# Sorted expert rows loaded by the expert block, and fewer projection jobs ahead of the first attention unit, in a two-layer MoE decoder on one core

**Profile.** The page is one execution under the profiler, slowest core; times in us unless marked ns, Lnnn a source line. Parts: engine busy times, 40 slices in busy tenths (PEclk is TensorE's granted clock), DMA queues, the critical chain, the costliest instruction groups (busy, mean ns, idle before and its releaser), DMA issues. The chain is left out here.

```text
span 1335.5 us, 22419 instructions
## 1 busy us (share of the span) xinstructions
PE 1096.7 (82%) x6440; PEld 761.7 (57%) x6440; DVE 691.8 (52%) x2472; ACT 630.2 (47%) x1801; POOL 415.4 (31%) x610
## 2 busy tenths in 40 slices
PE   3579898994199990799948999999993499999994
PEld 1468788883066550244336777777772266666662
DVE  5799987762034435788634647455542023333223
ACT  5145546461055320698836676676762133222221
POOL 4274455542100232333245344344342100000032
PEclk9989999997599995599968999999997699999998
DMA  9970000041442113411000000000023601222013
GB/s 315 286 185 1 1 17 1 17 189 36 137 202 95 52 62 112 186 61 59 13 0 1 1 2 17 1 11 8 2 111 134 255 2 71 119 101 90 13 48 126
DMA packets 44713, 104.88 MB, mean 79 GB/s; under 512 B 3456, under 2 KB 38080, under 8 KB 41920
## 3 DMA queue, kind: packets, MB, share of 16 engines
q1 hardware_dynamic: 40864, 93.33, 20.3%
q0 software_dynamic: 3744, 10.24, 2.2%
HBM read 67.03 MB, written 32.33 MB: 74 GB/s over the span
## 5 line engine op out<-in xcount | busy, mean ns | idle before, releaser
L1341 PE MATMUL bank<-ring,e_xsT 128*128 x552 | 263.3, 600 | 1.3 <-ACT e_xsT L1382 1.0
L703 ACT ACTIVATE a_p<-a_p,a_nmax 128x128 f32<-128x128 f32 (+1 forms) x384 | 170.0, 444 | 152.6 <-DVE a_nmax L1057 152.3
L855 POOL TENSOR_TENSOR a_p<-a_p,a_rinv 128x256 f32<-128x256 f32 x192 | 155.6, 832 | 221.7 <-DVE a_rinv L1065 221.5
L1415 DVE TENSOR_TENSOR e_hid<-e_up,bank 128x256 f32<-128x256 f32 x138 | 58.0, 421 | 283.6 <-ACT e_up L1389 232.0
L1389 ACT ACTIVATE e_up<-bank 128x256 f32<-128x256 f32 x138 | 53.0, 384 | 267.9 <-PE bank L1341 267.8
L1315 POOL DMA_INDIRECT ys<-rows,e_home x46 | 44.2, 960 | 354.7 <-DVE rows L1424 354.1
L1341 PEld LDWEIGHTS bank<-ring,e_xsT 128*128 128x128 f32 x552 | 105.3, 192 | 77.4 <-issue 70.8
L538 PE MATMUL bank<-a_yb,whi_qkv 128*128 128x256 f32 x640 | 138.0, 312 | 9.7 <-POOL wlo L296 6.8
L1057 DVE CUSTOM_DVE_ANT_0 a_p<-bank,con 128x128 f32<-128x128 f32 (+1 forms) x384 | 115.7, 352 | 52.5 <-issue 52.0
L1360 PE MATMUL bank<-ring,e_hidT 128*128 x552 | 141.7, 380 | 0.0
L538 PEld LDWEIGHTS bank<-a_yb,whi_qkv 128*128 128x128 f32 x640 | 105.5, 199 | 34.7 <-issue 30.7
(11 more groups left out here) (195 smaller groups left out, 1985.7 us busy)
## 6 DMA issues: line engine op xcount, KB each, us to landing
ring<-wm SPq DMA_DIRECT2D x6, 6144.0 KB, 18.3
xs<-g_zero SPq DMA_DIRECT2D x2, 9252.0 KB, 64.9
wraw<-wa SPq DMA_DIRECT2D x10, 1024.0 KB, 11.7
rows<-xs SPq DMA_DIRECT2D x46, 128.5 KB, 2.0
k_rep<-ctx_rep SPq DMA_DIRECT2D x4, 1024.0 KB, 5.1
ring<-ys SPq DMA_DIRECT2D x16, 256.0 KB, 5.6
x_xslot<-x_xq SPq DMA_DIRECT2D x16, 256.0 KB, 2.6
keys<-k_part SPq DMA_DIRECT2D x4, 512.0 KB, 2.6
```

Source lines behind the costliest of these rows:

```text
L703: nc.scalar.activation(p, p, ACT.Exp, scale=-1.0, bias=nmax[u % 3][:, k:k + 1], accum_out=total[u % 3][:, k:k + 1]).then_inc(expd, 1)
L855: nc.gpsimd.tensor_tensor(p, p, r[:, :, k:k + 1].to_broadcast([P, 2, n]), ALU.mult).then_inc(p_ok, 1)
L1341: mm = nc.tensor.matmul(psH[s % 2][:], xsT[:, t, k, :], ring[:, bass.ds(w, 2 * CF)], start=(k == 0), stop=(k == KB - 1))
L1415: nc.vector.tensor_tensor(hid[s % 2], up[s % 2], psH[s % 2][:, CF:2 * CF], ALU.mult).then_inc(hid_ok, 1)
```

**Starting point.**

| what | value |
|---|---|
| time, median of 3 | 1337.82 us |
| profiled execution | 1338.05 us, span 1335.5 us, mean granted clock 0.915 |
| busy, share of the span | PE 82%, DVE 52%, ACT 47%, POOL 31% |
| largest idle times of PE by releaser | 39.4 us ahead of expert phase 0, 34.5 us ahead of expert phase 1 |
| row tile load, issue to landing | 2.0 us median, 46 of them, 128.5 KB each |
| weight chunk load | 6144 KB, 18.3 us |

**Computes.**

```python
x = x + graph_mix(ctx_512, layernorm(x))                # top-76 of 256 similarities per row
x = x + ffn0(layernorm(x))                              # 16 heads of 128, 4 KV heads, rope, SiLU experts, F = 512
x = x + cross_attention(layernorm(x), ctx_512)
x = x + ffn1(layernorm(x))                              # 32 heads of 64, 8 KV heads, ReLU experts, F = 1024

def ffn(h):                                             # both ffn blocks
    h = h + attention(rmsnorm(h) * n1, wq, wk, wv, wo)  # causal, softmax over 256 keys
    t = rmsnorm(h) * n2
    top2, w = top_k(t @ gate, 2)                        # of 8 experts
    return h + sum(w_e * ((act(t @ w1[e]) * (t @ w3[e])) @ w2[e]) for e in top2)
```

**Change tried.** The 23 row loads move from SyncE's program at the end of the front block to its program at the start of the expert block; the wait for the scatter moves with them, and the semaphore for `src` goes away, since the barrier now stands between. Key rounding inside expert phase 0 starts at step 12 instead of 6. In both attentions only the first key job and the first two queries of batch 0 stand ahead of unit 0; its other key and value jobs are put into units 0 to 4. The norm coefficients of batch 0 are computed on VectorE, with one GpSimd operation for both powers. In layer 1 VectorE makes the low parts of the three projection weight pieces (it made one), and GpSimd those of the two output pieces in units 1 and 2.

```diff
-LAYERS = [Layer(0, 16, 4, 512, True, ACT.Silu, 3, 3, 5, (6, 9), (7, 8)),
-          Layer(1, 32, 8, 1024, False, ACT.Relu, None, 3, 5, (7, 8, 9, 10), (11, 12))]
+    def due(self, job, c, n=0):
+        return self.first[job][n] if c == 0 else (c - 1) * self.units + self.later[job][n]
+# first = {"A": (-1,), "M": (-1,), "X": (-1,), "K": k0, "V": (0, 1)}; k0 is the tuple ahead of k_at
+LAYERS = [Layer(0, 16, 4, 512, True, ACT.Silu, 3, 3, 5, (-1, 2), (6, 9), (7, 8)),
+          Layer(1, 32, 8, 1024, False, ACT.Relu, None, 3, 5, (-1, 2, 3, 4), (7, 8, 9, 10), (11, 12))]
...
-    PICKS, EARLY = 2 * TS * ROUNDS, 6
+    PICKS, EARLY = 2 * TS * ROUNDS, 5
...
         @block.sync            # front phase
-            sp.wait_ge(src_ok, 1)
-            sp.wait_ge(sent, NB * 2 * TS * 16)
-            for t in range(NSLOT):
-                r = sp.value_load(g["src"][0:1, t:t + 1], min_val=0, max_val=(NXS - 1) * P)
-                sp.dma_start(g["rows"][:, t, :], g["xs_dram"][lay.n][bass.ds(r, P), :]).then_inc(g["row_in"][t], 16)
...
         def _(pe):             # front phase
             turn_rows(0)
-            for n in range(KU):
-                keys(0, n)
-            for t in range(TS):
-                value_rows(0, t)
+            keys(0, 0)
             queries(0)
             queries(1)
...
         def _(pool):           # front phase
-            coefficients(0)
-            if lay.n == 1:
-                for p in range(1, PIECE_O):
-                    split_low(nc, g, nc.gpsimd, 1, p)
-            for n in range(KU):
-                rope("K", 0, n)
+            pool.wait_ge(chain, 4)
+            nc.gpsimd.tensor_tensor(coef[:, 10:12, :], coef[:, 0:5:4, :],
+                                    con[:, C_HALF:C_HALF + 2 * TS].rearrange("p (n t) -> p n t", n=2), ALU.pow).then_inc(chain, 1)
+            rope("K", 0, 0)
...
-                if lay.n == 0 and u in (1, 2):
-                    split_low(nc, g, nc.gpsimd, 0, PIECE_Q + u - 1)
+                if u in (1, 2):
+                    split_low(nc, g, nc.gpsimd, lay.n, PIECE_Q + u - 1)
...
         def _(dve):            # front phase
+            def first_coefficients():
+                mean, var = mv[:, 0:TS, 0], mv[:, 0:TS, 1]
+                c = [coef[:, i, :] for i in range(12)]
+                dve.wait_ge(means, TS)
+                nc.vector.tensor_scalar(c[0], var, EPS, None, ALU.add).then_inc(chain, 1)
+                dve.wait_ge(chain, 1)
+                nc.vector.reciprocal(c[2], c[0]).then_inc(chain, 1)
+                dve.wait_ge(chain, 2)
+                nc.vector.tensor_tensor(c[3], c[2], var, ALU.mult).then_inc(chain, 1)
+                dve.wait_ge(chain, 3)
+                nc.vector.tensor_scalar(c[4], c[3], EPS, None, ALU.add).then_inc(chain, 1)
+                dve.wait_ge(chain, 5)
+                nc.vector.tensor_tensor(c[6], c[10], c[11], ALU.mult).then_inc(chain, 1)
...
             moments(0)
+            first_coefficients()
             if lay.n == 0:
-                rounds(1, 1, 4)
+                rounds(1, 1, 3)
             if lay.n == 1:
-                split_low(nc, g, nc.vector, 1, 0)
+                for p in range(PIECE_Q):
+                    split_low(nc, g, nc.vector, 1, p)
             features(0)
-            for n in range(KU):
-                take("K", 0, n)
+            take("K", 0, 0)
...
-    KEYS_AT = [6 + 4 * n for n in range(2 * NB)]
+    KEYS_AT = [12 + 4 * n for n in range(2 * NB)]
...
         @block.sync            # expert phase
+            first = [sp.value_load(g["src"][0:1, t:t + 1], min_val=0, max_val=(NXS - 1) * P) for t in range(2)]
+            sp.wait_ge(g["sent"][lay.n], NB * 2 * TS * 16)
+            for t in range(NSLOT):
+                r = first[t] if t < 2 else sp.value_load(g["src"][0:1, t:t + 1], min_val=0, max_val=(NXS - 1) * P)
+                sp.dma_start(acc[:, t, :], g["xs_dram"][lay.n][bass.ds(r, P), :]).then_inc(row_in[t], 16)
```

More of the change, by code:

```diff
@@ L59, with __init__ @@
 class Layer:
-    def __init__(self, n, heads, kv, f, rope, act, a_at, m_at, x_at, k_at, v_at):
+    def __init__(self, n, heads, kv, f, rope, act, a_at, m_at, x_at, k0, k_at, v_at):
         self.n, self.heads, self.kv, self.rope, self.act = n, heads, kv, rope, act
-        self.a_at, self.m_at, self.x_at, self.k_at, self.v_at = a_at, m_at, x_at, k_at, v_at
+        self.first = {"A": (-1,), "M": (-1,), "X": (-1,), "K": k0, "V": (0, 1)}
+        self.later = {"A": (a_at,), "M": (m_at,), "X": (x_at,), "K": k_at, "V": v_at}
         self.hd = QW // heads
@@ L244, in __init__ @@
             for c in range(NB):
-                at = t - (c - 1) * lay.units
-                if lay.a_at is not None and (t == -1 if c == 0 else at == lay.a_at):
+                if lay.n == 0 and t == lay.due("A", c):
                     self.place("A", c)
-                if t == -1 if c == 0 else at == lay.x_at:
+                if t == lay.due("X", c):
                     self.place("X", c)
                 for n in range(lay.kunits):
-                    if t == -1 if c == 0 else at == lay.k_at[n]:
+                    if t == lay.due("K", c, n):
                         self.place("K", c, n)
                 for n in range(TS):
-                    if t == -1 if c == 0 else at == lay.v_at[n]:
+                    if t == lay.due("V", c, n):
                         self.place("V", c, n)
@@ L315, in front_phase @@
     xr = scratch(f"{tag}_xr", [P, TS, D])
-    coef = scratch(f"{tag}_coef", [P, 10, TS])
+    coef = scratch(f"{tag}_coef", [P, 12, TS])
     yb = [[scratch(f"{tag}_yb{i}_{h}", [P, KB, S], F32R) for h in range(2)] for i in range(2)]
@@ L396, in front_phase @@
     tail = sem(f"{tag}_tail")
-    src_ok = sem(f"{tag}_src_ok")
     exp_ok = sem(f"{tag}_exp_ok")
@@ L640, in _ @@
                     queries(u + 2)
-                for c in range(1, NB):
-                    at = u - (c - 1) * U
-                    if at == lay.a_at:
+                for c in range(NB):
+                    if lay.n == 0 and u == lay.due("A", c):
                         turn_graph(c)
-                    if at == lay.x_at:
+                    if u == lay.due("X", c):
                         turn_rows(c)
                     for n in range(KU):
-                        if at == lay.k_at[n]:
+                        if u == lay.due("K", c, n):
                             keys(c, n)
                     for t in range(TS):
-                        if at == lay.v_at[t]:
+                        if u == lay.due("V", c, t):
                             value_rows(c, t)
@@ L788, in _ @@
                     exponents(u)
-                for c in range(1, NB):
-                    at = u - (c - 1) * U
-                    if lay.n == 0 and at == lay.a_at - 1:
+                for c in range(NB):
+                    if lay.n == 0 and c and u == lay.due("A", c) - 1:
                         blend(c)
-                    if at == lay.x_at - 1:
+                    if c and u == lay.due("X", c) - 1:
                         normalize(c)
-                    if at == lay.x_at:
+                    if u == lay.due("X", c):
                         features(c)
                     for t in range(TS):
-                        if at == lay.v_at[t]:
+                        if u == lay.due("V", c, t):
                             value_rows(c, t)
@@ L910, in _ @@
                     rope("Q", u + 2)
-                if lay.n == 0 and u in (1, 2):
-                    split_low(nc, g, nc.gpsimd, 0, PIECE_Q + u - 1)
-                for c in range(1, NB):
-                    at = u - (c - 1) * U
-                    if at == lay.m_at:
+                if u in (1, 2):
+                    split_low(nc, g, nc.gpsimd, lay.n, PIECE_Q + u - 1)
+                for c in range(NB):
+                    if c and u == lay.due("M", c):
                         coefficients(c)
                     for n in range(KU):
-                        if at == lay.k_at[n]:
+                        if u == lay.due("K", c, n):
                             rope("K", c, n)
@@ L999, in graph_rounds @@
                     if c == 1 and at in (0, 1):
-                        rounds(1, EARLY + 2 * at, EARLY + 2 * (at + 1))
+                        rounds(1, EARLY + 2 * at, EARLY + 2 * (at + 1) + at)
                     if c > 1 and -6 <= at < 2:
                         rounds(c, (at + 6) * ROUNDS // 8, (at + 7) * ROUNDS // 8)
-                    if at == lay.a_at - 1:
+                    if u == lay.due("A", c) - 1:
                         threshold(c)
@@ L1010, in moments @@
                     nc.vector.bn_aggr(mv[:, b * TS + t, :], g["stat"][:, b * TS + t, :]).then_inc(means, 1)
+            def first_coefficients():
[11 more added lines that the diff above has]
+                nc.vector.tensor_tensor(c[6], c[10], c[11], ALU.mult).then_inc(chain, 1)
+                nc.vector.tensor_copy(c[1], c[10]).then_inc(chain, 1)
```

(20 more changed lines are left out.)

**Effect.** The kernel now needs 4.2% less time.

The kernel after takes 1281.14 us, the median of 4 runs (1279.27 to 1282.14), against 1337.15 us before in the same comparison: a ratio of 0.958, with a 95% interval of 0.956 to 0.961. The profiled execution took 1280.61 us, its span is 1278.8 us.

A forecast was written before the change was run, and what follows sets the result against it. TensorE was taken to bound the kernel at each place touched. Gains of 24 and 22 us at the expert starts, 9 in front phase 1 and 2 in front phase 0 sum to 57: 1337.8 - 57 = 1281 us, range 1267 to 1295.

The forecast's parts named there:

- That the loads keep ahead of TensorE: Expert phases: a row load goes out every 1.1 us, a step takes TensorE some 3 us, so loading stays ahead.
- the rival: Expert block: loads sharing queues with compute go out only every 5 us, about 1373 us; chance of slower 0.02.
- The size at the expert starts: Start of both expert phases: barrier first, one load and its landing exposed; 24 us off layer 0, 22 off layer 1.
- The term of layer 0: Start of expert phase 0: row loads behind the barrier take 24 us off.
- Front phase 1: Layer 1's front phase: earlier low weight parts about 4.5 us, filling the pipeline's start about 4.5 more, 9 us in all.
- filling the start of the pipeline: Front phase 1: key and value jobs behind unit 0 use TensorE's idle 6.5 us; with unblocked first division, about 4.5 us.
- Front phase 0: Layer 0's front phase: the same filling meets a busy VectorE, so only 2 us are gained.
- a VectorE too busy to take more: Layer 0's front phase: VectorE, busy 35.54 of 38.00 us, takes a key job and selection round more; gain only 2 us.
- The two openings: Starts of both front phases: 9 us off layer 1 and 2 us off layer 0.

**Why the prediction was right.**

**The main cause.** TensorE had stood idle for 39.4 and 34.5 us ahead of the two expert phases while SyncE, in front of the barrier, issued 23 row loads one after another, 25.04 and 24.71 us or 1.1 us each. Behind the barrier the same loads run beside TensorE, and only the first one's landing is waited for. The kernel before with only the loads moved (and key rounding started later with them) took 1292.65 us against 1336.1 us, so this part is 43.5 of the 56 us. With 12 of the 23 loads put back ahead of the barrier the kernel after took 1301.87 us, 20.7 us more than 1281.14: 0.86 us for each of the 24 loads, where a load's issue takes 1.08 us. The difference is what fell away in exchange: behind the barrier TensorE then no longer waits for address reads and a landing (1.53 + 2.15 us in layer 0, 1.28 + 2.00 us in layer 1 of the kernel after). With all 23 back, and key rounding early again, it took 1326.36 us, 24.5 us more for another 22 loads, 1.11 us each.

**That the loads keep ahead of TensorE** was the condition for it, and the rival (5 us per load once they overlap with compute, 1373 us) was its opposite. With the loads moved and the openings as before, 23 of them took 24.69 us behind the barrier, where they had taken 25.04 us in front of it, while a step mostly takes TensorE 2 to 3 us; the median landing was 2.1 us where it had been 2.0. From the first transpose of expert phase 1 to the end the time was 283.70 us in the kernel after against 282.88 us before.

**The size at the expert starts.** 24 and 22 us were predicted; the traces show 22.2 and 22.2 between the last scatter and the first transpose. The term of layer 0 was 1.8 us too large. The prediction let one load's issue and its landing stay exposed, and 25.04 - 1.1 - 2.0 is 21.9, not 24; it does not say where the rest was to come from. What stays in layer 0 is 12.05 us: the last scatter's 0.96 us, 7.41 us from its end to GpSimd's first operation in the expert block (2.75 us in layer 1, where no block that clears semaphores lies between), 1.53 us until SyncE's first load goes out (338.66 against 337.13 us), behind its two reads of addresses, and 2.15 us until it has landed.

**Front phase 1** was put at 9 us, 4.5 for the low parts of the weights that VectorE now makes and 4.5 for filling the start of the pipeline. Against the trace of before it gave 12.2 us, against the trace of the kernel with only the loads moved, whose front phase 1 is the same as before, 9.4 us. Both halves were well sized. The first projection stands 10.22 us behind the phase's first operation instead of 15.15, 4.9 us sooner. With the key and value jobs of layer 1 ahead of unit 0 again, and all else as in the kernel after, it took 1287.28 us against 1281.14; in the traces the move is worth 5.0 us, and the rest of the 6.1 us is within the scatter, part of it a stretch of the same code at a lower granted clock. The excess of 12.2 over 9 us is not an effect of the change that any run shows.

What makes equal code differ is TensorE's granted clock, a term that the prediction does not have. The windows run from one reciprocal of VectorE to the next; busy us of PE, PEld, DVE, ACT and POOL, then granted clock, DMA share and GB/s. First units 20 to 21 of layer 1, before and after, then units 12 to 13 of layer 0, before and with only the loads moved:

```profile
802.70:809.75 7.05, 6.52 (x43) 5.08 (x43) 2.90 (x18) 4.55 (x16) 2.51 (x4) 0.76 0.00 0
...
768.94:774.52 5.58, 5.04 (x43) 4.10 (x43) 2.91 (x18) 4.56 (x16) 2.50 (x4) 1.00 0.01 3
...
159.00:167.19 8.19, 6.11 (x43) 5.32 (x42) 7.68 (x32) 4.88 (x17) 3.78 (x5) 1.00 0.01 2
...
159.25:170.28 11.03, 8.79 (x41) 7.48 (x42) 7.76 (x32) 4.98 (x17) 3.79 (x5) 0.69 0.01 1
```

The first pair is 1.5 of the 12.2 us. Another 1.3 us lie in the opening of front phase 1: before and with only the loads moved the first projections start alike, but from 21.8 to 30 us behind the phase's start the granted clock was 0.70 against 0.88, with 35 recorded matmuls against 45. Why the clock was granted so was not tried.

**Front phase 0** was put at 2 us of gain; against the trace of before it lost 1.4 us, against the kernel with only the loads moved it gained 0.8 us. Neither sign is shown. The opening was 7.0 us shorter at unit 0, and the lead over the trace of before was -0.9 us at unit 2, 0.9 us from unit 4 to unit 7, 0.6 us at unit 12 and -1.1 us at unit 13. The last fall is the second pair above: the kernel after took 9.86 us there at a granted clock of 0.83, which lies between 8.19 us at 1.00 and 11.03 us at 0.69 with the front phase of before. The small gain that is left fits the 2 us within this scatter.

The prediction's reason for counting so little was a VectorE too busy to take more. That was not the main one up to unit 2. In the shifted schedule the threshold operation of VectorE fell onto GpSimd's subtraction that makes a low part of the weights: its two instructions took 5.82 us instead of 1.49, and TensorE waited 6.40 us for the result instead of 1.22. With GpSimd's two subtractions put right behind the norm factors, VectorE's work unchanged, the threshold took 1.89 us and the kernel 1277.23 us. Both operations read two operands from SBUF. The Trainium skill (SBUF — State Buffer, "Who interferes with whom") says that a VectorE instruction with two SBUF inputs contends with a GpSimd instruction that reads SBUF, and calls the shared ports an exclusive lock; the trace agrees, since the first of the two instructions, 0.47 us at its shortest elsewhere in the kernel, took 4.42 us, and the pair ended at 83.38 us, 1.69 us after GpSimd's operation ended at 81.69 us. The collision is not all of it. Without it the lead over the trace of before was 2.7 us at unit 2, 4.5 us at unit 4 and 4.0 us at unit 7. So of 7.0 us the collision took 3.6, and 2.5 had gone by unit 4 without it, beside the key job, the two value jobs and the selection round that now stand between the units. Which of them costs it was not tried.

**What is luck.** The time came out within 1 us of the forecast. 44.4 of the 46 us predicted for the expert starts are there. The two openings were put at 11 us together; by kernel times they gave 9.7 us on the kernel before and about 11.5 us on the one with the loads moved (1292.65 against 1281.14 us). That is as good as these terms can be tested, since the front phases of the same code differ by 2 to 3 us between two traces; the closeness of the sum is better than its terms. A further 2.31 us lie between the first transpose of expert phase 0 and front phase 1. The five kernels that have both the loads (all, or 11 of 23) behind the barrier and the new openings took 311.22 to 312.78 us there; before it was 313.58 us, with the new openings alone 313.60 us, and with the loads and key rounding alone 314.23 us. What these 2.3 us are stays open.

**Where 4.5 us more lay.** In layer 1, too, the two subtractions of GpSimd (4.6 us each, in units 1 and 2) held up the divisions. Placed ahead of the first division, in 19.6 us in which GpSimd was idle, they gave 1276.60 us, 4.5 us less than 1281.14. In the traces unit 4 came 5.0 us sooner. Here nothing collided: it is GpSimd's own time in the chain from scores to transposes. The two placements were not tried together.

**What to carry to other kernels.**

A loop of DMA issues in front of a barrier that all engines wait at costs its issue time, whatever the transfers overlap with; put it behind the barrier when the consumer needs only the first to begin, and count the issues (here 1.1 us each), not only the time to landing (2.0 us). Before trusting that an earlier start is worth its length, look for the next operation of GpSimd with SBUF operands and see which two-operand operation of VectorE will now land on it. Before a difference of 2 to 3 us between two traces is given to a change, compare equal code in both, with its granted clock. Large preparatory operations belong in the idle time ahead of an engine's first pipelined job, not between its first units.

**What the runs showed of the hardware.**

- One row load of SyncE with its address read from SBUF occupies it for 1.05 to 1.09 us, 23 in 24.25 to 25.08 us, in front of or behind a barrier, for 128.5 KB each.
- Behind its last indirect DMA GpSimd needed 2.75 us to get through one barrier with all other engines waiting, and 7.41 us through two barriers with a block of semaphore clears between (7.1 to 7.4 us in the other traces with the loads moved). Behind a long wait for SyncE the same single barrier had shown only 0.4 us (from 1052.18 us, the end of the issues, to 1052.58 us).
- A VectorE operation that takes one operand from PSUM and one from SBUF was not slowed by GpSimd's subtraction: the low part of the features took 0.88 us (two of 128x256) inside GpSimd's two subtractions of 9.06 us in all, and 0.88 us without one.
- The same 43 recorded matmuls of layer 1, units 20 to 21, took the step 5.57 to 5.59 us in three traces at a granted clock of 1.00 and 7.05 to 7.18 us in five at 0.76.
